# A graph layer with a mixture of experts: two-block lookahead, bias product on 128 rows, and other loads and row scales in the projection

## What was changed

- The bias row, its two fp16 parts and the row of ones span 128 partitions, not 33. All but two of the rows are zero.
- The rows of x are loaded and scaled in six sets (3, 4, 3, 4, 7, 4), not five; the row scales of three sets stand ahead of the indirect transfers of edges, not of two.
- The bias row has its own semaphore and is loaded ahead of the weights; VectorE takes the first moments ahead of finding the rows.
- TensorE turns a block two ahead of the one it projects, and ScalarE and VectorE follow in a new order.
- The one-hot batches and quads of the first block start two blocks later (`BUILD_AFTER` 22, not 20), and two batches of the second block are made ahead of the branch on the flag. TensorE's wait for the whole HW moves behind the read of the flag.

```diff
-PRO = [3, 4, 7, 7, 4]
+PRO = [3, 4, 3, 4, 7, 4]
-BUILD_AFTER = 20
-WINDOWS_AT = 11
-TURN_WINDOWS_BEFORE = 18
+BUILD_AFTER = 22
+WINDOWS_AT = 14
+TURN_WINDOWS_BEFORE = 21
+EARLY_QUADS = 2
+SCALES_AFTER = {0: 3, 2: 4}
...
-        brow_f = scratch(2 * D)[0:33, :]
-        brow = scratch(D)[0:33, :].bitcast(f16)
-        bias_one = scratch(64)[0:33, :].bitcast(f16)[:, 0:BT]
+        brow_f = scratch(2 * D)
+        brow = scratch(D).bitcast(f16)
+        bias_one = scratch(64).bitcast(f16)[:, 0:BT]
...
-            node_scales(0)
-            node_scales(1)
+            for c in range(3):
+                node_scales(c)
             pool.wait_ge(starts_made, 1)
             for s in range(NSEG):
...
-                if s == 1:
-                    node_scales(2)
-            for c in range(3, NPRO):
-                node_scales(c)
+                if s in SCALES_AFTER:
+                    node_scales(SCALES_AFTER[s])
+            node_scales(NPRO - 1)
...
-            act.wait_ge(own_w_loaded, 4 * DMA)
-            a.activation(wsn[:, 0, :, :], wsnf, ACT.Copy, scale=WSS).then_inc(wsn_hi, 1)
...
+            node_rows(0)
+            act.wait_ge(own_w_loaded, 2 * DMA)
+            a.activation(wsn[:, 0, :, :], wsnf, ACT.Copy, scale=WSS).then_inc(wsn_hi, 1)
+            node_rows(1)
+            turned_high(0)
+            node_rows(2)
+            turned_high(1)
+            node_rows(3)
+            for k in range(max(NB + 1, BUILD_AFTER + 1 + BQ)):
+                if 1 <= k <= NB:
+                    projected_high(k - 1)
+                if k + 2 < NB:
+                    turned_high(k + 2)
...
+                if k + 4 < NB:
+                    node_rows(k + 4)
...
             turn_h(0)
+            turn_h(1)
             pe.wait_ge(wsn_made, 1)
             pe.wait_ge(brow_made, 1)
             for b in range(NB):
                 if b == TURN_WINDOWS_BEFORE:
                     turn_windows()
-                if b + 1 < NB:
-                    turn_h(b + 1)
+                if b + 2 < NB:
+                    turn_h(b + 2)
...
             pe.wait_ge(flag_ready, 1)
-            pe.wait_ge(hw_lo, NB)
             flag = pe.value_load(irregular[0:1, 0:1], min_val=0, max_val=1)
...
+                    if j == 0:
+                        pe.wait_ge(hw_lo, NB)
                     pe.wait_ge(A_out, BQ * (j + 1))
...
+            x_moments_of(range(PRO_AT[0], PRO_AT[1]))
             dve.wait_ge(bounds_made, 3)
             find_rows()
-            x_moments_of(range(PRO_AT[0], PRO_AT[1]))
             x_moments_of(range(PRO_AT[1], PRO_AT[2]))
+            dve.wait_ge(brow_loaded, 2 * DMA)
+            link(v.tensor_scalar(brow, brow_f, WSS, None, ALU.mult))
+            v.scalar_tensor_tensor(brow[32:33, :], brow_f[32:33, :], WSS, brow[32:33, :], ALU.mult, ALU.subtract).then_inc(brow_made, 1)
             dve.wait_ge(wsn_hi, 1)
             v.scalar_tensor_tensor(wsn[:, 1, :, :], wsnf, WSS, wsn[:, 0, :, :], ALU.mult, ALU.subtract).then_inc(wsn_made, 1)
-            link(v.tensor_scalar(brow, brow_f, WSS, None, ALU.mult))
-            v.scalar_tensor_tensor(brow[32:33, :], brow_f[32:33, :], WSS, brow[32:33, :], ALU.mult, ALU.subtract).then_inc(brow_made, 1)
+            x_moments_of(range(PRO_AT[2], PRO_AT[3]))
             dve.wait_ge(rows_found, 1)
-            count_below(0)
-            hT_low(0)
-            count_below(1)
-            hT_low(1)
-            for s in range(2, NSEG):
+            for s in range(NSEG):
+                if s < 2:
+                    hT_low(s)
                 count_below(s)
             find_starts()
-            for k in range(NB + 3):
-                if 1 < k < NB:
-                    hT_low(k)
+            for k in range(BUILD_AFTER + BQ):
+                if k + 2 < NB:
+                    hT_low(k + 2)
                 if 0 <= k - WINDOWS_AT < 7:
                     window_keys(k - WINDOWS_AT)
-                if 0 <= k - BUILD_AFTER + 1 < BQ:
-                    onehots(k - BUILD_AFTER + 1)
-                if 0 <= k - 3 < NB:
-                    own_row(k - 3)
-                    hw_low(k - 3)
+                if 0 <= k - BUILD_AFTER < BQ:
+                    onehots(k - BUILD_AFTER)
+                if 1 <= k <= NB:
+                    own_row(k - 1)
+                    hw_low(k - 1)
...
             dve.wait_ge(edges_out, 2)
+            for q in range(BQ, BQ + EARLY_QUADS):
+                onehots(q)
...
                 for q in todo[0:3]:
-                    onehots(q)
+                    if q >= BQ + EARLY_QUADS:
+                        onehots(q)
```

More of the change, by code:

```diff
@@ L53 @@
 STAGES = 4
-PRO = [3, 4, 7, 7, 4]
+PRO = [3, 4, 3, 4, 7, 4]
 PRO_AT = [sum(PRO[:c]) for c in range(len(PRO) + 1)]
 NPRO = len(PRO)
-STATS_AT = {0: (7, 8), 1: (9, 10), 2: (11, 12), 3: (13,), 4: (14, 15), 5: (16, 17), 6: (18, 19), 7: (20,), 8: (21, 22), 9: (23, 24)}
-BUILD_AFTER = 20
-WINDOWS_AT = 11
-TURN_WINDOWS_BEFORE = 18
+STATS_AT = {0: (10, 11), 1: (12, 13), 2: (14, 15), 3: (16, 17), 4: (18, 19), 5: (20,), 6: (21, 22), 7: (23, 24)}
+BUILD_AFTER = 22
[3 more added lines that the diff above has]
+SCALES_AFTER = {0: 3, 2: 4}
 TAIL = [2, 4, 4, 4, 4, 4, 2, 1]
@@ L420, in build @@
         brow_zeroed = sem("brow_zeroed")
+        brow_loaded = sem("brow_loaded")
         brow_made = sem("brow_made")
@@ L893, in _ @@
             act.dma_start(dnext[0:BT - 1, :], dst_rows[1:BT, 0:1], allow_slow_non_contiguous=True).then_inc(dst_loaded, DMA)
+            act.wait_ge(brow_zeroed, 1)
+            for c in (0, 32):
+                act.dma_start(brow_f[c:c + 1, 0:D], gnn_b.rearrange("(a d) -> a d", a=1)).then_inc(brow_loaded, DMA)
             for c, e in ((0, w_self), (1, w_neigh)):
                 act.dma_start(wsnf[:, :, c * D:(c + 1) * D], e.rearrange("(k p) d -> p k d", p=P)).then_inc(own_w_loaded, DMA)
-            act.wait_ge(brow_zeroed, 1)
-            for c in (0, 32):
-                act.dma_start(brow_f[c:c + 1, 0:D], gnn_b.rearrange("(a d) -> a d", a=1)).then_inc(own_w_loaded, DMA)
-            act.wait_ge(own_w_loaded, 4 * DMA)
-            a.activation(wsn[:, 0, :, :], wsnf, ACT.Copy, scale=WSS).then_inc(wsn_hi, 1)
             def A_evict(j, s):
@@ L910, in A_evict, with node_rows, turned_high, projected_high @@
                              (p_A0[s % 2] if j == 0 else p_A[(BQ * j + s) % 4])[0:BT, 0:n * BT].rearrange("p (g h l) -> p h g l", h=NB, l=GD), ACT.Copy).then_inc(A_out, 1)
[L912 to L924, removed]
+            def node_rows(b):
+                if b in PRO_AT:
+                    act.wait_ge(x_stats, PRO_AT.index(b) + 1)
+                a.activation(H[:, b, :], X[:, b, :], ACT.Identity, bias=nmr0[:, b:b + 1], scale=rstd0[:, b:b + 1]).then_inc(h_made, 1)
+            def turned_high(b):
+                act.wait_ge(h_turned, b + 1)
+                if b >= 4:
+                    act.wait_ge(hw_summed, b - 3)
+                a.activation(hT[b % 4][:, 0, :, 0:BT], p_hT[b % 2], ACT.Copy).then_inc(hT_hi, 1)
+            def projected_high(b):
+                act.wait_ge(hw_summed, b + 1)
+                if b == 0:
+                    act.wait_ge(guarded, 4)
+                a.activation(HW[0:BT, b, 0:D], p_hw[b % 4][:, D:2 * D], ACT.Copy).then_inc(hw_hi, 1)
+            node_rows(0)
[11 more added lines that the diff above has]
+                    turned_high(k + 2)
+                if k == TURN_WINDOWS_BEFORE:
                     act.wait_ge(edges_turned, 1)
@@ L930, in _ @@
                     a.activation(gw16[:, :, 0, :], gw[:, :, :], ACT.Copy, scale=WSG).then_inc(gw_hi, 1)
[L931 to L937, removed]
+                if k + 4 < NB:
+                    node_rows(k + 4)
+                if k == BUILD_AFTER + 1:
                     act.wait_ge(cleared, 4)
-                if 0 <= k - BUILD_AFTER - 2 < BQ:
-                    A_evict(0, k - BUILD_AFTER - 2)
+                if 0 <= k - BUILD_AFTER - 1 < BQ:
+                    A_evict(0, k - BUILD_AFTER - 1)
             def x1_square(j):
@@ L1539, in _ @@
                     v.tensor_scalar(gw[:, :, :], gw[:, :, :], WSG, None, ALU.mult).then_inc(gw_made, 1)
-                if k == TURN_WINDOWS_BEFORE + 2:
+                if k == TURN_WINDOWS_BEFORE + 1:
                     dve.wait_ge(edges_out, 1)
@@ L1582, in _ @@
                 v.memset(AT[0][0:BT, :, 0:BT], 0.0)
-                v.memset(oh[hot_place(BQ - 1)][:, :, :, :], 0.0)
+                for q in range(BQ - 1, BQ + EARLY_QUADS):
+                    v.memset(oh[hot_place(q)][:, :, :, :], 0.0)
                 v.memset(edges[:, :, 1, :], FAR).then_inc(fb_ended, 1)
```

## What the kernel has to compute

```python
h = layernorm(x)
agg = segment_sum(h[src], dst, N)
deg = segment_sum(1, dst, N)
x = x + h @ W_self + (agg / max(deg, 1)) @ W_neigh + b
xh = layernorm(x)
logits = xh @ gate_w + gate_b
top, idx = top_k(logits, 2); w = softmax(top)
moe = sum over the 2 of w * (relu(xh @ w1[e] + b1[e]) @ w2[e] + b2[e])
x = x + layernorm(xh + moe) * gamma + beta
```

## Baseline

| what | before |
|---|---|
| median of 3 runs | 535.23 us (533.3 to 537.05) |
| the profiled execution's own time | 534.56 us |
| its span | 532.7 us |
| mean granted TensorE clock | 0.968 |
| busy, share of the span: TensorE products | 474.1 us, 89% |
| TensorE weight loads | 408.9 us, 77% |
| VectorE | 422.1 us, 79% |
| ScalarE | 389.7 us, 73% |
| GpSimd | 301.6 us, 57% |

### One profiled run, no edit

The page is one execution under the profiler, slowest core; times in us unless marked ns, Lnnn a source line. Parts: engine busy times, 40 slices in busy tenths (PEclk is TensorE's granted clock), DMA queues, the critical chain, the costliest instruction groups (busy, mean ns, idle before and its releaser), DMA issues.

```text
span 532.7 us, 14653 instructions
## 1 busy us (share of the span) xinstructions
PE 474.1 (89%) x5193; PEld 408.9 (77%) x5193; DVE 422.1 (79%) x1057; ACT 389.7 (73%) x966; POOL 301.6 (57%) x469
## 2 busy tenths in 40 slices
PE   1699979999998999999935899999999999999891
PEld 0355559899887888888824799999999998987581
DVE  4889687898989989989768578888777776865777
ACT  1456648898888988988752688888888888878320
POOL 4684002654655556555402477777787877663385
PEclk9999989999999999999975899999999999999997
DMA  9510022454543444321130333333333334223995
GB/s 213 112 37 1 1 81 80 136 145 131 144 137 127 124 146 125 124 80 40 31 119 14 71 96 118 108 115 119 111 104 105 98 93 111 64 62 85 240 263 147
DMA packets 45403, 56.69 MB, mean 106 GB/s; under 512 B 5672, under 2 KB 38176, under 8 KB 45331
## 3 DMA queue, kind: packets, MB, share of 16 engines
q1 hardware_dynamic: 37842, 39.41, 26.6%
q0 software_dynamic: 6464, 15.46, 10.1%
q10 hardware_dynamic: 1025, 0.89, 0.8%
HBM read 39.73 MB, written 17.99 MB: 108 GB/s over the span
## 4 chain that ended last, share of the span: by engine, by line
PE 53%; DMA 13%; DVE 10%; ACT 9%; issue 7%; POOL 5%; SPq 2%; ACTq 0%; DVEq 0%; POOLq 0%
PE PS L1345 15%; PE PS L1357 14%; DMA xh_tab<-arena 6%; PE PS L1224 5%; PE PS L1225 4%; PE PS L1143 4%; DMA W<-z_tab 4%; PE PS L1175 3%; ACT AGG L909 3%; PE PS L1333 3%; DMA arena<-xh_tab,tok_of 2%; DVE W L1503 2%; ACT W L1003 2%; SPq L704 1%; DMA W<-in_dst 1%
## 5 line engine op out<-in xcount | busy, mean ns | idle before, releaser
L1224 PE MATMUL PS<-arena,AGG 125*128 125x257 f16 (+1 forms) x625 | 147.8, 274 | 0.0
L1225 PE MATMUL PS<-arena,AGG 125*128 125x256 f16 x625 | 147.1, 273 | 0.0
L909 ACT ACTIVATE AGG<-PS 125x500 f16<-125x500 f32 (+1 forms) x175 | 91.7, 540 | 24.3 <-PE PS L1175 22.8
L1345 PE MATMUL PS<-arena,AGG 128*128 128x128 f16 x1536 | 97.4, 220 | 1.6 <-issue 1.2
L1357 PE MATMUL PS<-AGG,arena 128*128 128x256 f16 x768 | 95.6, 273 | 0.2 <-issue 0.2
L806 POOL DMA_INDIRECT arena<-xh_tab,tok_of x64 | 70.4, 1099 | 37.5 <-DVE tok_of L1786 15.0
L1345 PEld LDWEIGHTS PS<-arena,AGG 128*128 128x128 f16 x1536 | 89.5, 99 | 2.4 <-issue 1.6
L812 POOL DMA_INDIRECT z_tab<-arena,meta_of x64 | 73.9, 1154 | 30.5 <-issue 20.8
L1503 DVE TENSOR_TENSOR W<-table,arena 128x1024 f16<-128x1024 f16 x119 | 82.6, 712 | 2.5 <-PE PS L1175 2.1
L1357 PEld LDWEIGHTS PS<-AGG,arena 128*128 128x128 f16 x768 | 72.4, 98 | 9.1 <-issue 0.5
L1059 ACT ACTIVATE arena<-PS,arena 128x128 f32<-128x128 f32 x256 | 72.9, 368 | 8.3 <-PE PS L1345 1.6
(11 more groups left out here) (275 smaller groups left out, 847.0 us busy)
## 6 DMA issues: line engine op xcount, KB each, us to landing
W<-in_L_ffn_w SPq DMA_DIRECT2D x60, 256.0 KB, 3.2
W<-z_tab SPq DMA_DIRECT2D x5, 896.0 KB
out<-AGG SPq DMA_DIRECT2D x25, 125.0 KB
xh_tab<-arena SPq DMA_DIRECT2D x25, 125.0 KB
out<-W SPq DMA_DIRECT2D x5, 448.0 KB
W<-in_x SPq DMA_DIRECT2D x2, 784.0 KB
AGG<-out SPq DMA_DIRECT2D x6, 224.0 KB
arena<-xh_tab,tok_of POOLq DMA_INDIRECT x64
```

The source lines that it names most:

```text
L909: a.activation(AT[j % 2][0:BT, :, QT * GD * s:QT * GD * s + n * GD].rearrange("p h (g l) -> p h g l", l=GD), (p_A0[s % 2] if j == 0 else p ...
L1224: t.matmul(p_agg[j % 2], AT[j % 2][0:rows, h, :], HW[0:rows, h, D:HS - 1], start=(h == 0), stop=False)
L1225: ins = t.matmul(p_agg[j % 2][:, 0:D], AT[j % 2][0:BT, h, :], HW[0:BT, h, 0:D], start=False, stop=(h == NB - 1))
L1345: ins = t.matmul(p_h[s % 2][:, c * P:(c + 1) * P], w1e[:, s % 2, wa, k, c * P:(c + 1) * P], xT[:, s % 2, xa, k, :], start=(y == 0), stop=( ...
```

## A guess before measuring

The prediction took TensorE to bound the projection before, VectorE after the change, and TensorE from the loop on. The loop starting 6.2 us sooner, nearly all kept, gave 535.2 - 6.2 = 529.0 us, range 525.5 to 533.0.

## Timing with the edit

The kernel now needs 0.54% less time.

| what | before | changed kernel |
|---|---|---|
| median of 15 runs each | 535.30 us (532.72 to 537.39) | 532.52 us (529.55 to 536.31) |
| ratio, 95% interval | | 0.9946 (0.992 to 0.9972) |
| the profiled execution's own time, its span | 534.56, 532.7 us | 529.76, 527.9 us |
| mean granted TensorE clock of the profiled execution | 0.968 | 0.964 |

The change is 0.5% faster, 2.8 us by the medians. The forecast was 529.0 us, that is 6.2 us less than before; 532.52 us lies inside the stated range, near its upper end, but the gain is under half of the forecast one.

A forecast was written before the change was run, and what follows sets the result against it.

The forecast's parts named there:

- the cost of the bias product: In the projection, the bias product on 128 rows cuts a block from 1.91 to about 1.63 us; 25 blocks give 7.0 us.
- VectorE takes over: In the projection, with TensorE near 44.8 us, VectorE's 46.44 us, some 92% dense, becomes the limit; loop starts at about 68.2.
- nearly all is kept: From the aggregation loop on, the kernel is unchanged and TensorE-bound, so nearly all of the 6.2 us reaches the end.
- the way to no gain: Before the loop, VectorE and ScalarE order work worse, products wait, TensorE's clock falls at the loop's start; end near 536 us.

## Afterwards

### Why the prediction was wrong

The gain comes in the main from the bias product on 128 rows: alone, in the kernel before, it gives a ratio of 0.9934. The step that failed is that the lead at the loop was carried to the end, with no term for TensorE's clock, which falls behind TensorE's new waits. Keeping the clock up gave back 1.0 to 1.8 us by the medians (1.8 to 2.9 by the ratios) of the 3.5 us by which the forecast was missed; the rest stays open.

**Right: the cost of the bias product.** The claim was that a product on 33 rows can't hide its weight load nor that of the transposes behind it, and that 128 rows would cut a block of the projection from 1.91 to 1.63 us. It went to 1.62. This is the main cause of the measured gain: that part alone, put into the kernel before, gives a ratio of 0.9934 (0.991 to 0.9959), 533.36 us; with it alone undone, the changed kernel takes 535.95 us, ratio 1.0007 (0.9983 to 1.0031). The whole change measured 0.9946 and, in a second set of runs, 0.9924.

**Right in kind: VectorE takes over; the exact hit is partly luck.** The claim was that VectorE's 46.44 us of work, some 92% dense, would become the limit and put the loop's start at 68.2 us, 6.2 us sooner. In the first trace it was 68.24, and the four long waits of TensorE before it (2.33, 1.18, 1.55 and 1.31 us) all ended on VectorE. But VectorE had 44.63 us of work from 18.20 to 68.24 us, 89% dense: less work and looser, and the two misses cancel. No row gave the 92%. TensorE still set the pace up to 51.8 us, without a gap. And in a second execution of the changed kernel the loop started at 71.94 us.

**Wrong: "nearly all is kept".** The sum carried the 6.2 us at the loop's start to the end, with no term for TensorE's clock; the clock stood only in the sentence on the way to no gain. Before, TensorE was busy for 17.24 of the 18 us from 50 to 68 us; after, for 11.35. Those waits are TensorE's for VectorE, and around them the granted clock went from 2.4 to 1.2 GHz. Two places pay. At the loop's start the mean clock from 68 to 76 us is 0.63, and 6.15 us of lead shrink to 5.06 by the first product of the second block (the kernel before has a half-clock stretch there too, but a shorter one). Inside the projection the clock fell in one execution and not in the other: one trace shows 1.00 there, the other 0.50 from 56 to 62 us, and in that one the loop starts at 71.94 us, only 2.5 us sooner than before. Of the 3.70 us between the two, 2.09 arise from there on; 1.61 were lost earlier, 1.0 of them in the projection's second block, whose six products took 2.12 us and not 1.30. The kernel before with nothing but the wider bias starts the loop at 71.87 us in its one trace, so in such an execution little or nothing of the reordering may be left; two traces can't show it.

The test was to put 62 products that nobody reads into TensorE's waits in the changed kernel. Then the clock stays at 1.00 from 50 to 76 us, the second block of the loop comes 6.84 us sooner than before (76.39 against 83.23), and the median is 530.74 us, ratio 0.9891 (0.9866 to 0.9917): 5.8 us by the ratio, 4.7 by the medians of its set. With the shorter gap of the kernel before filled likewise (534.54 us, ratio 0.9981), the distance between the two filled kernels is 5.35 us at the second block and 3.8 us by the medians. So at the loop the forecast mechanism is worth about what was forecast, and the missing term was the clock that its own waits take away. Its size: 1.8 us at the second block's mark in one trace of the unfilled changed kernel (78.17 against 76.39), 4.4 us in the other, of which 1.6 had come before; in the whole time 1.0 to 1.8 us by the medians of two sets of the unfilled kernel (531.69 and 532.52 us against 530.74), 1.8 to 2.9 by the ratios (0.9924 and 0.9946 against 0.9891). The interval of one of the two sets overlaps that of the filled kernel, so the fall of the clock is shown, but its price only roughly.

The Trainium skill, "TensorE: Matmul & The Clock Gate", section "What's actually happening", says that the gate judges TensorE's activity on a timing of its own that doesn't restart with the kernel, so that the same kernel can come out differently from run to run. By that rule two executions of one kernel may differ after like waits. The two traces agree as far as they go: 2.33 us of idle without a fall and 2.57 us with one, and half pace in the projection's first block alone in one, in most of the second too in the other. The waits aren't equal, so this doesn't prove it.

**What stays open.** How often the clock falls inside the projection isn't known from two traces, nor whether the filled kernel keeps it in every execution, from one. And not all of the distance is accounted for: the changed kernel ended 3.5 us above the forecast, and filling gave back 1.0 to 1.8 of them by the medians. Besides, from the first fetch of the experts to the end, where no kernel here was changed, the traces take from 241.4 us (the changed kernel with 33 rows) to 247.0 us (the filled one), and 243.1 and 245.1 in the kernel before. A single trace can't say how much of that belongs to a kernel. For the same reason the 4.8 us between the first two spans (532.7 and 527.9) must not be read as the gain; the medians say 2.8. The other parts of the reordering (six loads, scales ahead of the transfers, one-hot batches made early) were not tried one by one.

### What to carry to other kernels

When a change frees the engine that set the pace, and another takes over, look at what the first one's new waits do to its clock: a stretch at the half clock can take back part of the gain, at a place behind the change. A small product on few rows between products on all 128 is worth padding with zero rows where the rows beside it are free: here that gave 0.28 us at each of 25 such products, and a ratio of 0.9934 by itself. Take the state of the clock and the marks of a stage from more than one trace before a difference of a few microseconds is put down to a mechanism.

### What the runs showed of the hardware

- A product of 256 columns on 33 rows takes 0.25 us in a stream of products on 128 rows, and the two transposes behind it 0.36; on 128 rows they take 0.11 and 0.22. Its weight load lasts 0.13 us either way, to 0.01 us, but starts only after 0.39 us of idle loader. The Trainium skill, "TensorE: Matmul & The Clock Gate", section "LDWEIGHTS (loading the stationary operand)", has a load's time depend on its columns and not on its rows. The trace agrees for the load by itself; what the few rows cost is its hiding, on both sides of the product.
- With TensorE's waits filled with products into unused PSUM, the trace shows a granted clock of 1.00 from 50 to 76 us, where it had fallen to 0.50 from about 67 to 74 us. The median went from 532.52 (a second set: 531.69) to 530.74 us.
- With a wait of 2.57 us of TensorE the clock fell to 1.2 GHz in one execution; with one of 2.33 us at the same place it didn't in another.
- The six products of 512 columns of the projection's first block took about 2.56 us, not 1.30, and in one execution those of the second block 2.12, while the granted clock of that stretch stood at 1.00: the lengths of the products tell more than the clock column there.
